# Identity on GpSimd, a smaller load of constants on ScalarE's queue, the value bias on TensorE, and a reordered front of an attention and mixture-of-experts kernel

## The chip, the cores and the metric

The kernel runs on the 8 cores of one Trainium2 chip (trn2). Each core takes one sequence of the batch; the cores don't talk to each other. The time is the device time of one execution, which is that of the slowest core, in microseconds (us), lower is better. A "span" is the time from a core's first to its last instruction.

## The reference

One transformer layer on x (8 sequences of 256 tokens, 128 channels): cross attention with 16 heads of 8 channels and a key mask, then a mixture of four gated feed-forward experts with hidden width 2730, of which each token takes two. All in float32. Cut to what matters:

```python
def layer(x, ctx, mask):
    h = layernorm(x)
    q, k, v = (heads(a @ w.T + b) for a, w, b in ((h, wq, bq), (ctx, wk, bk), (ctx, wv, bv)))
    scores = where(mask == 0, -inf, q @ k.T / sqrt(8))
    x = x + merge(softmax(scores) @ v) @ wo.T + bo
    h = layernorm(x)
    logits = h @ router_w
    weights = softmax over the top two of the four logits, zero elsewhere
    hidden = silu(h @ gate_w[e] + gate_b[e]) * (h @ up_w[e] + up_b[e])      # each expert e
    return x + sum(weights[e] * (hidden @ down_w[e] + down_b[e]) for e in range(4))
```

The rows of `x` and `ctx` are drawn at random; all biases, `bv` among them, are random too.

## The kernel before

Each engine runs its own list of instructions in order, and semaphores join the lists. The order within each list is written out by hand; no planner is involved. Five lists matter: SyncE (all loads), GpSimd, ScalarE, VectorE and TensorE.

**Front.** SyncE issues, in this order, x (`x0`), the weights of queries and keys (`w4`, slots 0 and 1), the transposed context (`ctx_sb`), a block of constants (`cst`, 128 rows of 182 floats: the 128x128 identity and 54 more columns), the first half of the mask, the values' weights (`w4`, slot 2), the second half of the mask, `bv` and `bo` (each read once for every partition), and then the experts' weights in steps. VectorE and GpSimd make the layer norm of the two x tiles (128 tokens each); TensorE transposes the tiles against the identity (`transpose_xn`, L726), VectorE copies each transpose out (`copy_xnT`, L480). ScalarE first copies the weights of queries and keys so that each of four groups g (four heads each) has its 32 columns four times (`wqk`, L318). A projection of keys (n = 1) or queries (n = 0) for group g is one product (`project`, L721). ScalarE rounds part of its rows into `qkhi` (`low_rows`, L322; it needs a scale and a bias from `cst`), and VectorE packs both parts into `qkpack` (`pack`, L465). The list `PROJ` (L40) is the order of the eight projections, and `packed(n, g)` is a projection's place in it, so that semaphore counts follow the list. The first query projection, for group 0, takes only the first token tile; the rest of it is the "late" product (L759). `keep_warm` (L730) puts products with a zero operand into TensorE's list, to keep it busy: 20 before the first projection, one in each of two gaps, and two after the scores of each of the first two units.

**Scores.** A unit is one token tile and one group, eight in all: units 0 to 3 are the first tile, 4 to 7 the second. Per unit, `by_head` (L198) multiplies the packed queries with a 0/1 column per head into `qhead`. VectorE does this for unit 0 (in two halves), GpSimd for all others (L270 and L276), each after the pack of its group. TensorE makes the scores (`score`, L763), VectorE masks them and takes the maximum (`tops`, L514: four instructions and their accumulator reads, "the first maximum" is that of unit 0), ScalarE takes the exponentials (L340), TensorE transposes the probabilities (L779) and weighs the values (L791). The mask enters as `maskb`, which GpSimd converts one half at a time (`key_bias`, L261). The values are one block of four TensorE instructions (L751, two for each half of the context); VectorE adds `bv` while it writes them to `vaug` (`make_values`, L484), and does so after the first maximum. Score products of unit 1, second half, wait for `vaug` (L772).

TensorE's list of the front, which its order binds:

```python
            keep_warm(FRONT_WARM, warm_bank)
            project(*PROJ[0])            # after weights and context
            transpose_xn(0)              # after cst
            project(*PROJ[1])
            transpose_xn(1)
            project(*PROJ[2])
            # values, project(*PROJ[3]), late, project(*PROJ[4]), scores of unit 0
```

**Rest.** After the eight units come the output projection, the second layer norm, and 44 steps of the experts (11 pairs of chunks for each of four), in which every float32 operand is split into two rounded parts (`whi`/`wlo`, `xhi`/`xlo`, `hhi`/`hlo`) and each product is made as three. The change doesn't touch them. `htail` (two small buffers that GpSimd clears in the front, L268) is used at the end of each expert.

## Time and profile before

| | |
|---|---|
| median of 3 runs | 135.89 us (135.36 to 136.22) |
| profiled execution, its own time | 136.31 us |
| its span, slowest core (core 2) | 134.5 us |
| spans of the eight cores | 132.5 to 134.5 us |
| mean granted TensorE clock of the cores | 0.987 (core 2) to 1.000 |
| busy on core 2: TensorE, ScalarE, VectorE, GpSimd | 126.8, 115.5, 100.7, 99.6 us |

The profile is of one execution; each row gives start and duration in us from the start of the core's span, the engine (PE is TensorE's products, PEld its weight loads, DVE VectorE, ACT ScalarE, POOL GpSimd, SPq SyncE's queue), the line of the kernel, output<-inputs, the shape, and in brackets how long the engine stood idle before it and what ended that. A line can be that of a helper. "Granted clock" (PEclk) is TensorE's clock as a share of 2.4 GHz. The page says that TensorE is busy for 94% of core 2's span, but a busy TensorE is not one at its peak, and the share is a mean over stages with different limits.

### The profile page before, as it was taken

What the parts mean: (1) busy time and instruction counts of PE and PEld (TensorE: products, weight loads), DVE (VectorE), ACT (ScalarE), POOL (GpSimd) and SP (SyncE); (2) the same over time, 40 slices, a digit from 0 to 9 for tenths busy, and PEclk for the clock granted to TensorE, in tenths of its full rate; (3) what the DMA queues carried; (4) which work ended last, traced back from release to release, by engine and by line L of the source; (5) the groups of instructions that cost most, each with busy time, mean ns of one, the idle gap of its engine ahead of it and who ended that gap; (6) DMA issues with size and microseconds to landing.
All of it is one profiled execution on the core that took longest, in us unless ns stands there. A gap on an engine that the chain in (4) does not pass through costs nothing.

```text
span 134.5 us, 3227 instructions; the slowest of 8 cores (132.5 to 134.5 us)
## 1 busy us (share of the span) xinstructions
PE 126.8 (94%) x1103; PEld 119.0 (89%) x1103; DVE 100.7 (75%) x286; ACT 115.5 (86%) x250; POOL 99.6 (74%) x74
## 2 busy tenths in 40 slices
PE   7995699999889999999999999999999999999990
PEld 5683588877679999999999999999999999999990
DVE  0696989996536898886867689779686876967682
ACT  4569689995559999999999999999999999999750
POOL 3444699993307999998998888999887899898200
PEclk9999779999999999999999999999999999999999
DMA  2618971344000777777459998666777666200001
GB/s 92 149 20 262 259 254 41 92 121 136 9 0 5 189 158 217 182 195 220 116 150 177 288 277 267 175 215 143 205 197 174 212 149 214 91 0 0 5 0 39
DMA packets 8800, 19.14 MB, mean 142 GB/s; under 512 B 1224, under 2 KB 3024, under 8 KB 8784
## 3 DMA queue, kind: packets, MB, share of 16 engines
q1 hardware_dynamic: 8784, 18.94, 51.1%
q8 instruction: 9, 0.15, 0.6%
q14 instruction: 7, 0.06, 0.2%
HBM read 18.80 MB, written 0.14 MB: 141 GB/s over the span
## 4 chain that ended last, share of the span: by engine, by line
PE 84%; DVE 5%; DMA 4%; SPq 2%; issue 2%; POOL 1%; ACT 0%
PE bank L906 15%; PE bank L909 15%; PE bank L907 15%; PE bank L933 8%; PE bank L926 7%; PE bank L927 7%; PE bank L787 5%; DMA bv_sb<-in_bv 4%; PE bank L803 3%; PE bank L775 3%; DVE bank L524 1%; DVE qkpack L469 1%; POOL qhead L201 1%; PE bank L937 0%; PE bank L842 0%
## 5 line engine op out<-in xcount | busy, mean ns | idle before, releaser
L289 POOL TENSOR_TENSOR wlo<-wraw,whi 128x768 fp32r<-128x768 f32 (+1 forms) x44 | 80.9, 1841 | 12.8 <-ACT whi L424 11.8
L673 DVE SCALAR_TENSOR_TENSOR bank<-bank,wbias,gact 128x256 f32<-128x256 f32 x84 | 37.3, 488 | 20.9 <-ACT gact L402 20.9
L906 PE MATMUL bank<-xhi,whi 128*128 128x256 f32 x172 | 48.7, 283 | 0.4 <-ACT xhi L367 0.4
L909 PE MATMUL bank<-xlo,whi 128*128 128x256 f32 x172 | 48.3, 281 | 0.0
L907 PE MATMUL bank<-xhi,wlo 128*128 128x256 f32 x172 | 48.2, 281 | 0.0
L402 ACT ACTIVATE gact<-bank,wbias 128x256 f32<-128x256 f32 x88 | 37.4, 483 | 3.8 <-PE bank L909 2.2
L424 ACT ACTIVATE whi<-wraw 128x768 fp32r<-128x768 f32 (+1 forms) x41 | 35.2, 858 | 0.1
L906 PEld LDWEIGHTS bank<-xhi,whi 128*128 128x128 f32 x172 | 32.3, 188 | 0.6 <-ACT xhi L367 0.6
L909 PEld LDWEIGHTS bank<-xlo,whi 128*128 128x128 f32 x172 | 32.6, 189 | 0.0
L907 PEld LDWEIGHTS bank<-xhi,wlo 128*128 128x128 f32 x172 | 32.3, 188 | 0.0
L690 DVE TENSOR_TENSOR hlo<-bank,hhi 128x512 fp32r<-128x512 f32 x40 | 27.3, 683 | 0.2
L418 ACT ACTIVATE hhi<-bank 128x512 fp32r<-128x512 f32 x40 | 24.5, 612 | 0.0
L926 PE MATMUL bank<-hhi,whi 128*128 128x256 f32 x84 | 22.0, 284 | 0.0
L927 PE MATMUL bank<-hhi,wlo 128*128 128x256 f32 x84 | 22.0, 282 | 0.0
L933 PE MATMUL bank<-hlo,whi 128*128 128x256 f32 x84 | 17.3, 283 | 0.0
L927 PEld LDWEIGHTS bank<-hhi,wlo 128*128 128x128 f32 x84 | 16.0, 190 | 0.0
L926 PEld LDWEIGHTS bank<-hhi,whi 128*128 128x128 f32 x84 | 15.8, 188 | 0.0
L347 ACT ACTIVATE prob<-bank,negtop 128x256 f32<-128x256 f32 x32 | 13.2, 481 | 0.7 <-DVE negtop L524 0.7
L524 DVE CUSTOM_DVE_ANT_0 bank<-bank,maskb 128x256 f32<-128x256 f32 x32 | 12.8, 449 | 0.6 <-PE bank L775 0.6
L933 PEld LDWEIGHTS bank<-hlo,whi 128*128 128x128 f32 x84 | 13.1, 189 | 0.0
L775 PE MATMUL bank<-qkpack,qhead 128*128 128x256 f32 x32 | 8.5, 355 | 2.6 <-DVE vaug L488 1.4
L201 POOL TENSOR_TENSOR qhead<-qkpack,cst 128x512 fp32r<-128x512 f32 x7 | 7.1, 1044 | 4.7 <-DVE qkpack L469 4.7
(123 smaller groups left out, 138.6 us busy)
## 6 DMA issues: line engine op xcount, KB each, us to landing
wraw<-in_wpair SPq DMA_DIRECT2D x40, 384.0 KB, 3.8
wraw<-in_wlast SPq DMA_DIRECT2D x4, 320.0 KB, 3.1
mixb<-shares SPq DMA_DIRECT2D x1, 512.0 KB, 7.2
mask_sb<-in_mask SPq DMA_DIRECT2D x2, 128.0 KB, 3.6
x<-in_x SPq DMA_DIRECT2D x1, 128.0 KB, 2.4
w<-in_wts SPq DMA_DIRECT2D x1, 128.0 KB, 2.3
ctx_sb<-in_ctxT SPq DMA_DIRECT2D x1, 128.0 KB, 3.2
w<-in_wts SPq DMA_DIRECT2D x2, 64.0 KB, 6.1
```

The lines of the kernel that those rows point to most:

```text
L289: pool.tensor_tensor(lo[:, 0:w], raw[:, 0:w], hi[:, 0:w].bitcast(F32), ALU.subtract).then_inc(s_w, 1)
L402: ins = act.activation(gact[m % 2][0:rows, c * S:(c + 1) * S], gate_bank[m % 2][0:rows, c * S:(c + 1) * S], ACT.Silu, bias=wbias[0:rows, e ...
L418: act.activation(hhi[m % HID_RING][:, :], up_bank[m % UP_RING][:, :], ACT.Copy).then_inc(s_hhi, 1)
L424: act.activation(whi[m % SPLIT_RING][:, 0:w], wraw[m % RAW_RING][:, 0:w], ACT.Copy).then_inc(s_wha, 1)
L673: ins = dve.scalar_tensor_tensor(out=dst, in0=src, scalar=bias, in1=gate, op0=ALU.add, op1=ALU.mult)
L690: dve.tensor_tensor(hlo[m % HID_RING][:, :], up_bank[m % UP_RING][:, :], hhi[m % HID_RING][:, :].bitcast(F32), ALU.subtract).then_inc(s_hl ...
L906: pe.matmul(dst, hi, xhi[:, :], start=True, stop=False)
L907: pe.matmul(dst, lo, xhi[:, :], start=False, stop=False)
L909: return pe.matmul(dst, hi, xlo[:, :], start=False, stop=True)
L926: pe.matmul(dst, hi[:, at[c]], high[c], start=(pair, c) == (0, 0), stop=False)
L927: pe.matmul(dst, lo[:, at[c]], high[c], start=False, stop=False)
L933: ins = pe.matmul(dst, hi[:, at[c]], low[c], start=False, stop=False)
```

## The change

- **Loads.** `cst` leaves SyncE's queue. ScalarE issues the load of its last 54 columns as the first thing in its list; the identity isn't loaded any more. `bv` is loaded as one row (`bv_row`) right behind the values' weights, ahead of the second half of the mask.
- **Identity.** GpSimd makes it with one instruction (`affine_select`) into `ident_sb`, after its first clears; TensorE waits for it (`s_ident`).
- **TensorE's front.** 19 zero products instead of 20; the first transpose comes ahead of the first key projection; `PROJ` puts the first query projection second; the second transpose comes after the third projection. The value block gets, for each half, a product of a row of ones with `bv_row`, summed into the same bank, which waits for the load.
- **ScalarE.** The copies of the weights of keys and queries are cut: group 0 of the keys, group 0 of the queries, the other groups of the keys, and after the first two roundings the other groups of the queries. ScalarE copies the values into `vaug`, after its fourth rounding.
- **VectorE.** `make_values` is gone. The front's order is both packs of group 0, half of unit 0's `by_head`, the copy of the second x tile, the other half, then the packs of group 1.
- **GpSimd.** The clears of `htail` and the second half of the mask come after the `by_head` of unit 3, ahead of that of unit 4.
- **Zero products.** Twelve instead of two after the scores of unit 1; still two after those of unit 0.

```diff
--- before.py
+++ after.py
@@ -37,9 +37,9 @@
 EPS = 1e-5
 
 
-PROJ = [(1, 0), (1, 1), (0, 0), (0, 1), (1, 2), (0, 2), (1, 3), (0, 3)]
+PROJ = [(1, 0), (0, 0), (1, 1), (0, 1), (1, 2), (0, 2), (1, 3), (0, 3)]
 DIRECT = 2
-FRONT_WARM, GAP_WARM, EARLY_WARM, TAIL_WARM = 20, 1, 2, 8
+FRONT_WARM, GAP_WARM, EARLY_WARM, TAIL_WARM = 19, 1, (2, 12), 8
 
 
 C_ID, C_LO, C_HEAD, C_GE, C_GT, C_N = 0, P, P + 2, P + 6, P + 22, P + 38
@@ -63,13 +63,14 @@
 
 
         cst = sb("cst", [P, C_ALL])
-        ident = cst[:, C_ID:C_ID + P]
+        ident_sb = sb("ident_sb", [P, P])
+        ident = ident_sb[:, :]
         w4 = sb("w4", [P, 4, P])
         wqk = sb("wqk", [P, 2, G, 4, 32])
         bqk_sb = cst[:, C_BQK:C_ALL].rearrange("p (a n g) -> p a n g", a=2, n=2)
         wo_sb = sb("wo_sb", [P, DIRECT, P])
         warm = sb("warm", [P, 1], BF16)
-        bv_sb, bo_sb = sb("bv_sb", [P, P]), sb("bo_sb", [P, P])
+        bv_row, bo_sb = sb("bv_row", [1, P]), sb("bo_sb", [P, P])
         x0 = sb("x0", [P, QT, P])
         xb = sb("xb", [P, QT, P])
         x1 = sb("x1", [P, QT, P])
@@ -154,7 +155,7 @@
         s_proj, s_v, s_vaug = sem("qk_projected"), sem("v_projected"), sem("values_made")
         s_qkhi, s_pack = sem("qk_low_rows_rounded"), sem("qk_packed")
         s_late, s_late_lo, s_late_pack = sem("late_projected"), sem("late_low_rows_rounded"), sem("late_packed")
-        s_warm = sem("warm_set")
+        s_warm, s_ident = sem("warm_set"), sem("identity_made")
         s_qhd, s_qhp = sem("qhead_made_vector"), sem("qhead_made_pool")
         s_mb, s_xb = sem("maskb_made"), sem("bias_added")
         s_sc, s_top, s_exp, s_pt = sem("scores_done"), sem("top_made"), sem("probs_made"), sem("probs_transposed")
@@ -208,12 +209,11 @@
             sp.dma_start(x0[:, :, :], x.rearrange("(t p) c -> p t c", p=P)).then_inc(s_x, 16)
             sp.dma_start(w4[:, 0:2, :], wts[:, 0:2, :]).then_inc(s_wqkv, 16)
             sp.dma_start(ctx_sb[:, :], ctxT).then_inc(s_ctx, 16)
-            sp.dma_start(cst[:, :], consts).then_inc(s_cst, 16)
             by_tile = mask.rearrange("(t p) k -> p t k", p=P)
             sp.dma_start(mask_sb[:, 0, :], by_tile[:, 0, :]).then_inc(s_mask, 16)
             sp.dma_start(w4[:, 2:3, :], wts[:, 2:3, :]).then_inc(s_wv, 16)
+            sp.dma_start(bv_row[:, :], bv.unsqueeze(0)).then_inc(s_bv, 16)
             sp.dma_start(mask_sb[:, 1, :], by_tile[:, 1, :]).then_inc(s_mask1, 16)
-            sp.dma_start(bv_sb[:, :], bv.partition_broadcast(P)).then_inc(s_bv, 16)
             sp.dma_start(bo_sb[:, :], bo.partition_broadcast(P)).then_inc(s_bo, 16)
             for m in range(STEPS):
                 if m == 2:
@@ -249,6 +249,9 @@
             pool.memset(vaug[:, :, :, DK:DK + 1], 1.0).then_inc(s_pset, 1)
             pool.memset(euler[:, :], 2.718281828459045).then_inc(s_pset, 1)
 
+            pool.affine_select(ident, one[:, :].to_broadcast([P, P]), pattern=[[-1, P]], compare_op=ALU.is_equal, fill=0.0, base=0,
+                               channel_multiplier=1).then_inc(s_ident, 1)
+
             def reciprocal_deviations(r_s, variances):
 
                 return pool.tensor_tensor(r_s, variances, expo[:, 0:variances.shape[-1]], ALU.pow)
@@ -264,14 +267,13 @@
                 pool.tensor_scalar(maskb[:, t, :], mask_sb[:, t, :], 0.0, NEG, ALU.is_equal, ALU.mult).then_inc(s_mb, 1)
 
             key_bias(0)
-            for r in range(2):
-                pool.memset(htail[r][:, :].bitcast(F32), 0.0).then_inc(s_pset, 1)
             pool.wait_ge(s_cst, 16)
             for g in range(1, G):
                 pool.wait_ge(s_pack, packed(0, g))
                 by_head(pool, g, 0, HG, 0).then_inc(s_qhp, 1)
-                if g == 1:
-                    key_bias(1)
+            for r in range(2):
+                pool.memset(htail[r][:, :].bitcast(F32), 0.0).then_inc(s_pset, 1)
+            key_bias(1)
             pool.wait_ge(s_late_pack, 1)
             for g in range(G):
                 by_head(pool, g, 0, HG, 1).then_inc(s_qhp, 1)
@@ -310,13 +312,19 @@
 
         @block.scalar
         def _(act):
+            act.dma_start(cst[:, C_LO:C_ALL], consts[:, C_LO:C_ALL]).then_inc(s_cst, 16)
             act.wait_ge(s_pset, 2)
             act.activation(preload[:, 0:1], one[:, :], ACT.Exp)
 
+            def copy_weights(n, g0, g1):
+
+                act.activation(wqk[:, n, g0:g1, :, :], w4[:, n, 32 * g0:32 * g1].rearrange("p (g c) -> p g c", c=32).unsqueeze(2)
+                               .to_broadcast([P, g1 - g0, 4, 32]), ACT.Copy).then_inc(s_wqk, 1)
+
             act.wait_ge(s_wqkv, 16)
-            for n in (1, 0):
-                act.activation(wqk[:, n, :, :, :], w4[:, n, :].rearrange("p (g c) -> p g c", g=G).unsqueeze(2)
-                               .to_broadcast([P, G, 4, 32]), ACT.Copy).then_inc(s_wqk, 1)
+            copy_weights(1, 0, 1)
+            copy_weights(0, 0, 1)
+            copy_weights(1, 1, G)
             act.wait_ge(s_cst, 16)
 
             def low_rows(n, g):
@@ -334,7 +342,16 @@
                 act.activation(qkhi[:, 0, 0, P:S], late_bank, ACT.Identity, bias=bqk_sb[:, 1, 0, 0:1],
                                scale=cst[:, C_LO:C_LO + 1]).then_inc(s_late_lo, 1)
 
-            for n, g in PROJ[0:6]:
+            low_rows(*PROJ[0])
+            low_rows(*PROJ[1])
+            copy_weights(0, 1, G)
+            for n, g in PROJ[2:4]:
+                low_rows(n, g)
+            act.wait_ge(s_v, 1)
+            act.wait_ge(s_pset, 4)
+            act.activation(vaug[:, :, :, 0:DK], v_bank[:, 0:S].rearrange("p (t h d) -> p t h d", t=QT, d=DK),
+                           ACT.Copy).then_inc(s_vaug, 1)
+            for n, g in PROJ[4:6]:
                 low_rows(n, g)
 
             def exponentials(u):
@@ -481,14 +498,6 @@
                 dve.wait_ge(s_tx, t + 1)
                 dve.tensor_copy(xnT[:, t * P:(t + 1) * P], xnT_bank[:, t * P:(t + 1) * P]).then_inc(s_xnT, 1)
 
-            def make_values():
-                dve.wait_ge(s_v, 1)
-                dve.wait_ge(s_bv, 16)
-                dve.wait_ge(s_pset, 4)
-                dve.tensor_tensor(vaug[:, :, :, 0:DK], v_bank[:, 0:S].rearrange("p (t h d) -> p t h d", t=QT, d=DK),
-                                  bv_sb[:, :].rearrange("p (h d) -> p h d", d=DK).unsqueeze(1)
-                                  .to_broadcast([P, QT, HEADS, DK]), ALU.add).then_inc(s_vaug, 1)
-
 
             dve.wait_ge(s_x, 16)
             spread_of(0, loaded_x, stat, s_stat)
@@ -497,19 +506,18 @@
             add_epsilon(0, mv, s_stat, s_var)
             aggregate(1, stat, mv, s_stat)
             add_epsilon(1, mv, s_stat, s_var)
-            for t in range(QT):
-                normalise(t, xn, loaded_x, mv, rstd, s_rstd, s_xn)
+            normalise(0, xn, loaded_x, mv, rstd, s_rstd, s_xn)
+            normalise(1, xn, loaded_x, mv, rstd, s_rstd, s_xn)
+            copy_xnT(0)
             dve.wait_ge(s_cst, 16)
-            copy_xnT(0)
             pack(*PROJ[0])
+            pack(*PROJ[1])
+            dve.wait_ge(s_pack, packed(0, 0))
+            by_head(dve, 0, 0, 2, 0).then_inc(s_qhd, 1)
             copy_xnT(1)
-            for n, g in PROJ[1:3]:
+            by_head(dve, 0, 2, 4, 0).then_inc(s_qhd, 1)
+            for n, g in PROJ[2:4]:
                 pack(n, g)
-
-            dve.wait_ge(s_pack, packed(0, 0))
-            for j in range(0, HG, 2):
-                by_head(dve, 0, j, j + 2, 0).then_inc(s_qhd, 1)
-            pack(*PROJ[3])
 
             def tops(u):
 
@@ -569,8 +577,6 @@
 
             for u in range(UNITS):
                 tops(u)
-                if u == 0:
-                    make_values()
                 if u < 2:
                     for n, g in PROJ[4 + 2 * u:6 + 2 * u]:
                         pack(n, g)
@@ -735,24 +741,29 @@
 
             pe.wait_ge(s_warm, 1)
             keep_warm(FRONT_WARM, warm_bank)
+            pe.wait_ge(s_ident, 1)
+            transpose_xn(0)
             pe.wait_ge(s_wqk, 1)
             pe.wait_ge(s_ctx, 16)
             project(*PROJ[0])
-            pe.wait_ge(s_cst, 16)
-            transpose_xn(0)
+            keep_warm(GAP_WARM, idle_bank)
+            pe.wait_ge(s_wqk, 2)
+            pe.wait_ge(s_xnT, 1)
             project(*PROJ[1])
-            keep_warm(GAP_WARM, idle_bank)
-            pe.wait_ge(s_xnT, 1)
+            pe.wait_ge(s_wqk, 3)
+            project(*PROJ[2])
             transpose_xn(1)
-            pe.wait_ge(s_wqk, 2)
-            project(*PROJ[2])
             pe.wait_ge(s_wv, 16)
             for kt in range(QT):
-                ins = pe.matmul(v_bank[:, kt * P:(kt + 1) * P], ctx_sb[:, kt * P:(kt + 1) * P], w4[:, 2, :],
-                                start=True, stop=True)
+                pe.matmul(v_bank[:, kt * P:(kt + 1) * P], ctx_sb[:, kt * P:(kt + 1) * P], w4[:, 2, :],
+                          start=True, stop=False)
+                pe.wait_ge(s_bv, 16)
+                ins = pe.matmul(v_bank[:, kt * P:(kt + 1) * P], one[0:1, :].to_broadcast([1, P]), bv_row[:, :],
+                                start=False, stop=True)
             ins.then_inc(s_v, 1)
             keep_warm(GAP_WARM, idle_bank)
             pe.wait_ge(s_xnT, 2)
+            pe.wait_ge(s_wqk, 4)
             project(*PROJ[3])
 
             pe.wait_ge(s_pack, packed(1, 0))
@@ -860,7 +871,7 @@
                     for n, g in PROJ[5:8]:
                         project(n, g)
                 if u < 2:
-                    keep_warm(EARLY_WARM, warm_bank)
+                    keep_warm(EARLY_WARM[u], warm_bank)
                 if u >= 3:
                     weigh_values(u - 3)
             for half in range(2):
```

## Rows read from the trace of the kernel before

**Rows 1.** The spans of the cores, two of the eight.

```profile
core 0: 132.5 us, clock 1.000
...
core 2: 134.5 us, clock 0.987
```

**Rows 2.** The chain that ended last, core 2, 0 to 20 us: start, length, what.

```profile
10.94 1.08 issue
```

**Rows 3.** DMA issues of core 2: tensor, count, KB, us from issue to landing.

```profile
ctx_sb<-in_ctxT SPq DMA_DIRECT2D x1, 128.0 KB, 3.2
...
cst<-in_consts SPq DMA_DIRECT2D x1, 91.0 KB, 3.4
...
bv_sb<-in_bv SPq DMA_DIRECT2D x1, 64.0 KB, 7.9
```

**Rows 4.** Core 2, busy time in a stretch; after POOL: granted clock, DMA share, GB/s.

```profile
15.20:18.80 3.60, 3.49 (x18) 3.09 (x17) 3.41 (x17) 3.01 (x8) 3.21 (x4) 0.53 0.92 291
```

**Rows 5.** Timeline of TensorE on core 2, the front.

```profile
0.88 4.37 PE L733 MATMUL bank<-warm 128*128 128x256 bf16 x20 [0.88 <-POOL warm L244]
5.09 0.67 PE L723 MATMUL bank<-ctx_sb,wqk 128*128 128x256 f32 x2
...
7.01 0.71 PE L751 MATMUL bank<-w,ctx_sb 128*128 128x128 f32 x4
...
7.67 0.60 PE L723 MATMUL bank<-xnT,wqk 128*128 128x256 f32 x2
```

**Rows 6.** Timeline of ScalarE on core 2, the front.

```profile
3.52 1.15 ACT L318 ACTIVATE wqk<-w 128x512 f32<-128x512 f32 x2 [1.30 <-DMA w<-in_wts]
5.86 1.64 ACT L327 ACTIVATE qkhi<-bank,cst 128x256 fp32r<-128x256 f32 x3 [1.20 <-PE bank L723]
```

**Rows 7.** Timeline of VectorE on core 2, the front.

```profile
4.51 0.35 DVE L459 TENSOR_SCALAR xn<-x,mv,rstd 128x128 f32<-128x128 f32 x1 [0.31 <-POOL rstd L254]
...
6.46 0.48 DVE L469 SCALAR_TENSOR_TENSOR qkpack<-bank,cst,qkhi 128x256 fp32r<-128x256 f32 x1
6.86 0.28 DVE L482 COPY xnT<-bank 128x128 f32<-128x128 f32 x1
...
7.92 0.76 DVE L201 TENSOR_TENSOR qhead<-qkpack,cst 128x256 fp32r<-128x256 f32 x2
...
9.32 0.43 DVE L524 CUSTOM_DVE_ANT_0 bank<-bank,maskb 128x256 f32<-128x256 f32 x1
```

**Rows 8.** Timeline of GpSimd on core 2, the front.

```profile
3.93 1.07 POOL L254 TENSOR_TENSOR rstd<-mv,expo 128x1 f32<-128x1 f32 x2 [2.15 <-DVE mv L455]
```

**Rows 9.** Timeline of TensorE on core 5, the first key projection.

```profile
5.83 0.67 PE L723 MATMUL bank<-ctx_sb,wqk 128*128 128x256 f32 x2 [0.60 <-DMA ctx_sb<-in_ctxT]
```

**Rows 10.** Timelines of VectorE, GpSimd and TensorE on core 0.

```profile
9.44 0.43 DVE L524 CUSTOM_DVE_ANT_0 bank<-bank,maskb 128x256 f32<-128x256 f32 x1
...
10.93 0.42 DVE L488 TENSOR_TENSOR vaug<-bank,bv_sb 128x256 f32<-128x256 f32 x1
...
7.08 0.56 POOL L268 MEMSET htail<- 128x256 f32 x2
...
10.69 1.07 POOL L264 TENSOR_SCALAR maskb<-mask_sb 128x256 bf16<-128x256 int32 x1
...
14.51 4.05 POOL L201 TENSOR_TENSOR qhead<-qkpack,cst 128x512 fp32r<-128x512 f32 x4 [1.24 <-DVE qkpack L469]
...
15.60 0.51 PE L775 MATMUL bank<-qkpack,qhead 128*128 128x256 f32 x2 [0.67 <-POOL qhead L201]
...
17.73 0.50 PE L775 MATMUL bank<-qkpack,qhead 128*128 128x256 f32 x2
...
35.94 0.39 PE L906 MATMUL bank<-xhi,whi 128*128 128x256 f32 x1 [0.37 <-ACT xhi L367]
```

**Rows 11.** SyncE's queue on core 2: issue of the context and of the values' weights.

```profile
1.71 0.42 SPq L210 DMA_DIRECT2D ctx_sb<-in_ctxT  x1
...
3.12 0.43 SPq L214 DMA_DIRECT2D w<-in_wts  x1
```

## The prediction

> **What bounds the kernel now.** I read the spans of the eight cores first: core 2 is slowest with 134.5 us, core 0 fastest with 132.5 [rows 1]. The profiled execution took 136.31 us, 1.81 more than its slowest span; the median of the three timed runs, 135.89, is 0.42 below it, so this execution was a somewhat unlucky one. The feed-forward part is not the question: on core 0 it begins at 35.94 us [rows 10] and the span ends 96.56 later, with TensorE full. What differs between cores is the front, which is what the change rewrites. On core 2 the chain of waits shows 1.08 us, from 10.94 to 12.02, in which VectorE stands before it adds the value bias [rows 2]; the load of bv took 7.9 us to land [rows 3]. After that hole TensorE's granted clock was 0.53 from 15.2 to 18.8 us, so mostly at the 1.2 GHz level [rows 4]. On core 0 bv was there in time. From the start of the first masked maximum (9.44) to the first gate product (35.94) core 0 needs 26.50 us [rows 10]; core 2 starts its first maximum at 9.32 [rows 7] and still ends 2.0 us later, so it loses about 2.1: 1.08 in the hole and about 1.0 by the clock. That is all the change can take from core 2; but the time is that of the slowest of eight cores, and the next ones are set by the front itself. The last thing to see: on core 0 TensorE is continuously busy from the score product at 15.60 on, one unit per 17.73 - 15.60 = 2.13 us [rows 10]. Whatever delays a score product from there on is not won back.
>
> **The change, part by part.** Let p be the start of the first key projection: 5.09 on core 2 [rows 5], 5.83 on core 5, which waited 0.60 for the context [rows 9].
>
> *Start.* GpSimd makes the identity inside its idle 2.15 us before 3.93 [rows 8]. The trace has no such instruction; its bounds are 0 and the 1.07 us of a 128x256 mask conversion [rows 10], and twice that is still hidden. The constants' DMA on ScalarE's queue delays the table load by one issue, 0.43 us by SyncE's [rows 11], inside ScalarE's 1.30 us wait for the weights [rows 6]: cost 0, without that cover 0.43. On SyncE's queue everything behind the context moves up one slot; that only helps the mask and the values' weights. The transpose no longer waits for 91 KB of constants, but the normalised x is ready only at 4.51 + 0.35 = 4.86 [rows 7], and the context lands at 1.71 + 3.2 = 4.9 [rows 3, 11], so p stays at 5.1 at best. One zero product fewer (4.37 / 20 = 0.22 us [rows 5]) gains nothing for the same reason. The 54 constants now run beside x, weights and context instead of behind them. Before, the 91 KB were issued one slot (0.43) after the context and took 3.4 instead of 3.2 us [rows 3], so they landed 0.63 behind it. The new 27 KB, in 128 rows of 216 bytes, cost the context between 0 and 0.63; by bytes it is 0.2, which I take.
>
> The Trainium skill (DMA: Bandwidth & Descriptors, Issuing engines are not separate DMA queues) says that loads issued by ScalarE and by SyncE run on the same 16 engines and interleave, and that a second issuing engine saves issue time alone. The same page's Specifications want at least 512 bytes per transfer for line rate, with a read-modify-write below. By these two rules the small rows would cost the context the upper bound rather than the share by bytes; no row here shows rows of 216 bytes in front.
>
> *From p to the first maximum.* Before, the copy of the second x tile comes right behind the first key pack, at 6.86, and the second query projection starts at 7.67 = p + 2.58 [rows 5, 7]. Now VectorE does both packs of group 0 and half the head products before that copy, while TensorE's queue still holds the second query projection, the late one and a key projection ahead of the first score. Worked out: key pack at 6.46 = p + 1.37 [rows 7]; ScalarE rounds key and then query rows from 5.86, 1.64 / 3 = 0.55 each [rows 6], so the query is ready at p + 1.87; its pack lies between a 128-wide copy (0.28) and a 256-wide pack (0.48) [rows 7], say 0.36: p + 2.23; half the head products, 0.76 / 2 [rows 7]: p + 2.61; two semaphores, 0.08 in all (the gaps between such rows are 0.03 to 0.05); the copy, 0.28: p + 2.97 = 8.06 on core 2. From there to the maximum the order is as before, 9.32 - 7.67 = 1.65 us. The first maximum thus starts at p + 4.62 instead of p + 4.23: **+0.39** on a core whose loads were in time.
>
> The last of the four weight copies (three groups, under the 0.58 of a whole one [rows 6]) follows the query rounding and is done by p + 2.45, before the second query projection wants it. The value block gets four more TensorE instructions for bv. The four there took 0.71 [rows 5], so four more cost 0.44 to 0.71. Values' weights were there by 7.01 [rows 5] and are now issued a slot earlier, some 6.5: 6.6 + 0.5 + 0.5 + 0.1 for the zero product is 7.7, against the 8.06 above. Hidden, with 0.3 to spare; at the upper bound, and with the weights no earlier, up to 0.4 late.
>
> *First maximum to the gate.* VectorE loses the value addition, 0.42 long [rows 10], 0.34 with the overlap of 0.08 of neighbouring rows (6.46 + 0.48 against 6.86 [rows 7]): **-0.34**, as it lies between the maximum and the packs that feed GpSimd. ScalarE's copy in its place, some 0.55 by its other rows of that size [rows 6], delays the roundings of groups 1 and 2, which VectorE wants only after the 1.5 us of the first maximum: hidden, else 0.5.
>
> GpSimd: the second mask conversion (1.07, at 10.69) and the two clears (0.56, at 7.08) stood in its waits [rows 10]. They now stand between the head product of group 3 (14.51) and the first of the second tile, which were neighbours: four in 4.05, 1.01 each. That first one was done at 14.51 + 2.02 = 16.53 and used at 17.73 [rows 10]: 1.20 of slack against 1.63 of work. **+0.43**, in the stretch where TensorE is full. The three products behind it have 2.13 us per unit and need 1.01.
>
> Twelve zero products instead of two after the second unit's scores: ten more at 0.11 (half of the 0.22 above) are 1.1 us at the full level, 2.2 at the lower one, ahead of the third unit's scores. TensorE waits there for GpSimd anyhow, and 0.67 again before 15.60 [rows 10]. Cost 0; at the lower level some 0.5. They fill the hole behind which core 2's clock fell [rows 4].
>
> **Sum.** p + 4.62 + 26.50 - 0.34 + 0.43 + 96.56 = p + 127.77. With core 5's p of 5.83, a core that waited for its context, and 0.2 for the constants, the span is 133.8, and with 1.81 outside it **135.6 us**: 0.7 below the profiled run, 0.3 (0.2%) below the median. The disturbed core gains its 2.1 us and is no longer last; ordinary cores lose about half a microsecond, since the front is longer by 0.39 and GpSimd's two jobs leave their cover.
>
> **Rivals.**
> - *The loads come sooner, and GpSimd's jobs stay covered.* Then every core runs as the best: 5.09 + 127.77 - 0.43 = 132.43, so 134.2 us. For: 64 KB of constants and the 128 rows of bv leave the queues. Against: the context stands ahead of both and holds core 5 [rows 9], and 1.63 us doesn't fit 1.20. Chance 0.17.
> - *bv blocks TensorE's queue* (slower). The addition waited late, on VectorE; the products wait near 7.4 (8.06 less 0.6), with all projections and scores queued behind. Issued near 3.12, the slot of the values' weights [rows 11], bv must land in 4.3 us. Context and constants take 3.2 and 3.4, bv took 7.9 [rows 3]. At 7.9 it comes at 11.0, 3.6 late; on core 2 that is 5.09 + 127.77 + 3.6 = 136.5, so 138.3 us. Against: one row instead of 128. Chance 0.13.
> - *Another latecomer takes core 2's place.* Of eight cores one is late by something else each time; the three runs spread over 0.86, and half of that on top is 136.0 us. Chance 0.14.
> - *The constants in front cost the upper bound*, 0.63 instead of 0.2: 136.0 us. Chance 0.10. The rules from the Trainium skill's page DMA: Bandwidth & Descriptors, quoted above, speak for it.
> - The forecast: 0.46.
>
> **How the numbers follow.** About 1% (1.36 us) is what a measurement of this kernel can tell from no change. Faster than 134.53: the first rival, 0.16 (a little of it stays above). Slower than 137.25: the second, 0.13. The rest, 0.71, is within 1%. The range runs from the first rival's 134.2 to 136.6, which takes in the third and fourth and the open 0.4 to 0.5 of the bias products or the zero products on top; it leaves out the blocked queue.
>
> **What would show it.** In the changed kernel: no VectorE wait for bv; the second query projection near p + 3 and the first maximum near p + 4.6; GpSimd's clears and mask conversion between its third and fourth head product of the loop, and a TensorE wait of about 0.4 us for GpSimd at the fifth unit's first score; granted clock 1.00 from 11 to 20 us on all cores. I'm wrong if the second query projection starts by p + 2.6 (front not longer), if TensorE doesn't wait at the fifth unit, or if it waits for bv.

## The result, and the profile after

The change made the kernel slower by 0.9%: 136.33 us against 135.26 (medians of 20 executions each), ratio 1.0093 (95% interval 1.0065 to 1.012). The forecast was 135.6, below the times shown of before; the movement has the other sign. The profiled execution after took 135.88 us, with spans of 133.4 to 134.1. Executions over 1.5% longer than the fastest of their kernel, or with one half of the chip at a lower clock, are left out of every ratio, and runs e9, e11 to e14 and e17 had so few others that only their traces are used.

The spans after, two of the eight (core 5 is the slowest), to be compared with [rows 1]:

```profile
core 2: 133.8 us, clock 0.999
...
core 5: 134.1 us, clock 0.996
```

Core 2's hole is gone, as forecast: its loads (tensor, count, KB, us to landing; [rows 3]) no longer hold 128 copies of bv, and from 15.2 to 18.8 us its granted clock is 1.00 where it was 0.53 [rows 4].

```profile
ctx_sb<-in_ctxT SPq DMA_DIRECT2D x1, 128.0 KB, 3.4
...
cst<-in_consts ACTq DMA_DIRECT2D x1, 27.0 KB, 2.5
```

```profile
15.20:18.80 3.60, 2.82 (x34) 2.14 (x32) 3.60 (x20) 3.60 (x11) 3.40 (x5) 1.00 0.75 261
```

But all eight cores are now nearly as late as that one had been. TensorE on core 3 after (timeline; start, length), a core whose loads came in time, is to be compared with [rows 5] and [rows 10]:

```profile
5.23 0.30 PE L734 MATMUL bank<-ident_sb,xn 128*128 128x128 f32 x1 [0.29 <-DVE xn L476]
5.50 0.67 PE L729 MATMUL bank<-ctx_sb,wqk 128*128 128x256 f32 x2
...
6.89 0.39 PE L758 MATMUL bank<-w,ctx_sb 128*128 128x128 f32 x2
7.20 0.48 PE L761 MATMUL bank<-bv_row,one 1*128 1x128 f32 x2
7.62 0.49 PE L758 MATMUL bank<-w,ctx_sb 128*128 128x128 f32 x2
8.03 0.48 PE L761 MATMUL bank<-bv_row,one 1*128 1x128 f32 x2
8.45 0.28 PE L739 MATMUL bank<-warm 128*128 128x256 bf16 x1
8.57 0.60 PE L729 MATMUL bank<-xnT,wqk 128*128 128x256 f32 x2
...
18.59 0.51 PE L786 MATMUL bank<-qkpack,qhead 128*128 128x256 f32 x2 [0.36 <-POOL qhead L202]
...
36.79 0.38 PE L917 MATMUL bank<-xhi,whi 128*128 128x256 f32 x1 [0.36 <-ACT xhi L384]
```

The value block lasts from 6.89 to 8.45, 1.56 us (core 2 before: 7.01 to about 7.55). The second query projection starts at p + 3.07 without any wait in its row: it stands in the queue behind the block. VectorE on the same core [rows 7]:

```profile
6.96 0.74 DVE L486 SCALAR_TENSOR_TENSOR qkpack<-bank,cst,qkhi 128x256 fp32r<-128x256 f32 x2 [1.09 <-ACT qkhi L335]
7.74 0.42 DVE L202 TENSOR_TENSOR qhead<-qkpack,cst 128x256 fp32r<-128x256 f32 x1
8.08 0.28 DVE L499 COPY xnT<-bank 128x128 f32<-128x128 f32 x1
8.28 0.42 DVE L202 TENSOR_TENSOR qhead<-qkpack,cst 128x256 fp32r<-128x256 f32 x1
...
9.80 0.48 DVE L486 SCALAR_TENSOR_TENSOR qkpack<-bank,cst,qkhi 128x256 fp32r<-128x256 f32 x1 [0.71 <-ACT qkhi L335]
10.21 0.43 DVE L532 CUSTOM_DVE_ANT_0 bank<-bank,maskb 128x256 f32<-128x256 f32 x1
```

The copy of the second x tile ends at 8.36 and the first maximum starts at 10.21 = p + 4.71. From there to the gate product it is 36.79 - 10.21 = 26.58 (26.50 before), on all eight cores within 0.01. GpSimd on core 3 [rows 8, 10] has the identity and the moved jobs:

```profile
1.88 0.29 POOL L252 TENSOR_SCALAR_AFFINE_SELECT ident_sb<-one 128x128 f32<-128x128 f32 x1
...
14.94 1.04 POOL L202 TENSOR_TENSOR qhead<-qkpack,cst 128x512 fp32r<-128x512 f32 x1 [1.24 <-DVE qkpack L486]
15.92 0.56 POOL L275 MEMSET htail<- 128x256 f32 x2
16.45 1.07 POOL L267 TENSOR_SCALAR maskb<-mask_sb 128x256 bf16<-128x256 int32 x1
17.49 4.05 POOL L202 TENSOR_TENSOR qhead<-qkpack,cst 128x512 fp32r<-128x512 f32 x4
```

With p for the start of a core's first key projection, the means over the eight cores, before and after, are: p 5.52 and 5.60, first maximum p + 4.24 and p + 4.98, the way to the gate product 26.50 (six of the eight cores before) and 26.58. So an ordinary core loses 0.08 + 0.74 + 0.08 = 0.9 us. And in 5 of the 18 comparable executions after, one core ends at 135.6 to 135.8 us with every other at 134.9 or below; those are the times of 137.4 to 137.6. The two that the ratio leaves out, 138.45 and 140.41 us, have such cores as well, at 135.7 to 138.7 with mean granted clocks of 0.985 or more. So a late core is there in 7 of 20 executions, and the ratio holds only a part of its cost.

### The profile page after: what moved, and what is told of

It is laid out like the page before. It is cut to its first block, busy times and chain, and to the rows that moved or that the text cites. A ratio compares the mean times of both kernels' runs of the same rounds, so it can differ in the third digit from the quotient of the medians.

```text
span 134.1 us, 3258 instructions; the slowest of 8 cores (133.4 to 134.1 us)
## 1 busy us (share of the span) xinstructions
PE 127.5 (95%) x1116; PEld 119.5 (89%) x1116; DVE 100.0 (75%) x285; ACT 115.2 (86%) x253; POOL 99.8 (74%) x75
## 4 chain that ended last, share of the span: by engine, by line
PE 85%; DVE 6%; POOL 3%; DMA 2%; issue 2%; ACT 1%
PE bank L917 16%; PE bank L920 15%; PE bank L918 15%; PE bank L944 8%; PE bank L937 7%; PE bank L938 7%; PE bank L798 4%; PE bank L814 3%; DMA x<-in_x 2%; PE bank L786 2%; DVE bank L532 1%; DVE qkpack L486 1%; PE bank L729 1%; POOL qhead L202 1%; POOL rstd L257 1%
## 5 line engine op out<-in xcount | busy, mean ns | idle before, releaser
L798 PE MATMUL bank<-ident_sb,prob 128*128 128x128 f32 x64 | 9.5, 274 | 0.0
```

## The experiments

Theory A: the value block (products of one row among products of 128) holds TensorE's queue. Theory B: VectorE's new order holds it. Beside them stand GpSimd's jobs, the load of the constants in front, and whatever makes single cores late.

**e1, without the bias products** (bv is then missing from the values).

```diff
-                pe.matmul(v_bank[:, kt * P:(kt + 1) * P], ctx_sb[:, kt * P:(kt + 1) * P], w4[:, 2, :],
-                          start=True, stop=False)
-                pe.wait_ge(s_bv, 16)
-                ins = pe.matmul(v_bank[...], one[0:1, :].to_broadcast([1, P]), bv_row[:, :], start=False, stop=True)
+                ins = pe.matmul(v_bank[:, kt * P:(kt + 1) * P], ctx_sb[:, kt * P:(kt + 1) * P], w4[:, 2, :],
+                                start=True, stop=True)
```

> The changed kernel without the two bias products on TensorE (bv is then left out of the values). Theory A, TensorE's queue is too long: the value block shrinks from 1.55 to 1.7 us to about 0.55, the second query projection starts when VectorE has copied the second x tile, p + 2.95 to 3.0, instead of p + 3.1 to 3.8, and the cores end 0.2 to 0.7 us earlier; the slowest, 0.2 to 0.3, so about 136.0 us where the changed kernel has 136.3. Theory B, VectorE's order and the late start alone: the second query projection stays where it is, and so does the time, 136.3. If single cores that end near 135.7 us are due to a late bv in TensorE's queue, none is left here.

136.11 us, ratio 1.0096 (1.0062 to 1.0131): no gain. TensorE on core 1 of this run:

```profile
5.93 0.65 PE L730 MATMUL bank<-ctx_sb,wqk 128*128 128x256 f32 x2
...
7.41 0.61 PE L759 MATMUL bank<-w,ctx_sb 128*128 128x128 f32 x4
7.86 0.27 PE L740 MATMUL bank<-warm 128*128 128x256 bf16 x1
8.82 0.70 PE L730 MATMUL bank<-xnT,wqk 128*128 128x256 f32 x2 [0.69 <-DVE xnT L500]
```

The block is 0.45, and now the query projection waits 0.69 us for VectorE's copy, at p + 2.89; the first maximum starts at p + 4.64 (4.63 to 4.66 on five cores). That is theory B with the price forecast (p + 4.62). The products cost what is on top of it: 0.07 on cores such as core 3 above (p + 4.71). On cores 2, 4 and 7 of the changed kernel more comes on top, since the block waits for the values' weights; core 7 has the longest wait:

```profile
5.37 0.67 PE L729 MATMUL bank<-ctx_sb,wqk 128*128 128x256 f32 x2
...
7.23 0.49 PE L758 MATMUL bank<-w,ctx_sb 128*128 128x128 f32 x2 [0.29 <-DMA w<-in_wts]
...
9.01 0.60 PE L729 MATMUL bank<-xnT,wqk 128*128 128x256 f32 x2
```

Its block starts at p + 1.86 instead of p + 1.39 and its first maximum at p + 5.29; cores 2 and 4 have p + 5.15 and p + 5.05. By these rows a block of 0.45 from p + 1.86 would have ended ahead of the copy. The times of e1 don't show any of this. In its profiled execution x came later (p 5.5 to 6.4, mean 5.92); whether that held for the others is open.

**e2, bias products of 128 rows** (a cleared tile whose first row is bv).

```diff
-                ins = pe.matmul(v_bank[...], one[0:1, :].to_broadcast([1, P]), bv_row[:, :], start=False, stop=True)
+                ins = pe.matmul(v_bank[...], one[:, :].to_broadcast([P, P]), bv_rows[:, :], start=False, stop=True)
```

> The changed kernel, its bias products made with 128 rows (bv in the first row, zeros below) instead of one row. Theory A1, the switch between products of 128 rows and of 1 row is what costs (0.42 us per pair instead of 0.22): block about 1.0 us, second query projection at p + 2.95 to 3.0 as without bias products, 136.0 us. Theory A2, four more instructions cost that whatever their shape: block 1.6 us, 136.3 us.

136.06 us, ratio 1.0079 (1.0041 to 1.0118). TensorE on core 1:

```profile
6.90 0.39 PE L760 MATMUL bank<-w,ctx_sb 128*128 128x128 f32 x2
7.12 0.39 PE L763 MATMUL bank<-bv_rows,one 128*128 128x128 f32 x2
7.34 0.39 PE L760 MATMUL bank<-w,ctx_sb 128*128 128x128 f32 x2
7.57 0.39 PE L763 MATMUL bank<-bv_rows,one 128*128 128x128 f32 x2
...
8.42 0.70 PE L731 MATMUL bank<-xnT,wqk 128*128 128x256 f32 x2 [0.36 <-DVE xnT L501]
```

Start to start 0.22 where the one-row pairs of the changed kernel take 0.42. In the rows of the weight loads (PEld) each pair's first load starts 0.10 to 0.11 ahead of its product here, and together with it there (7.20, 7.61, 8.03 on core 3). The block is 0.89 here, 0.45 without the products and 1.56 in the changed kernel: 0.44 is the four more instructions, 0.67 the change of shape. The projection behind it again waits for the copy.

**e3, GpSimd's jobs back** (the clears and the second mask conversion where they were before).

```diff
+            for r in range(2):
+                pool.memset(htail[r][:, :].bitcast(F32), 0.0).then_inc(s_pset, 1)
             pool.wait_ge(s_cst, 16)
             for g in range(1, G):
                 pool.wait_ge(s_pack, packed(0, g))
                 by_head(pool, g, 0, HG, 0).then_inc(s_qhp, 1)
-            for r in range(2):
-                pool.memset(htail[r][:, :].bitcast(F32), 0.0).then_inc(s_pset, 1)
-            key_bias(1)
+                if g == 1:
+                    key_bias(1)
```

> The changed kernel with GpSimd's two clears and second mask conversion back in its earlier waits. Theory: TensorE's wait of 0.36 to 0.43 us for GpSimd at the fifth unit goes and nothing takes its place, since TensorE is full from there to the gate: from the first maximum to the first gate product 26.15 instead of 26.58 us, 135.9 us. Rival: VectorE or ScalarE is then late at the fifth unit, the stretch stays at 26.5, 136.3 us.

135.75 us, ratio 1.0048 (1.0024 to 1.0071). TensorE on core 3: the fifth unit's first score has no wait, and the gate product follows the first maximum (10.05) by 26.14; 26.14 to 26.16 on all cores. The move cost 0.43 to 0.44, as forecast.

```profile
17.99 0.51 PE L787 MATMUL bank<-qkpack,qhead 128*128 128x256 f32 x2
...
36.19 0.39 PE L918 MATMUL bank<-xhi,whi 128*128 128x256 f32 x1 [0.37 <-ACT xhi L385]
```

**e5, the constants back on SyncE's queue**, behind the context (54 columns, nothing else changed).

```diff
-            act.dma_start(cst[:, C_LO:C_ALL], consts[:, C_LO:C_ALL]).then_inc(s_cst, 16)
...
             sp.dma_start(ctx_sb[:, :], ctxT).then_inc(s_ctx, 16)
+            sp.dma_start(cst[:, C_LO:C_ALL], consts[:, C_LO:C_ALL]).then_inc(s_cst, 16)
```

> Only the load of the 54 constants moves: from ScalarE's queue, where it runs ahead of everything, to SyncE's queue behind the context. Theory C (the load in front delays x, and with it the first transpose and the first key projection, by 0.1 to 0.3 us): x is there at 3.2 on the mean instead of 3.45, the first key projection starts at 5.4 instead of 5.6 on the mean, and the ratio to before falls from 1.009 to about 1.007. Rival (the start is spread by the loads' own variation and the constants are not it): x and the first key projection stay at 3.45 and 5.6 on the mean, the ratio stays at 1.009. In both, first maximum to gate product stays at 26.58.

135.7 us, ratio 1.0065 (1.004 to 1.0091). Mean over the cores of one profile each: x is used from 3.17 instead of 3.45, p is 5.43 instead of 5.60. That is theory C, 0.2 to 0.3 us; the ratio points the same way, though its interval overlaps that of the change.

**e4 and e6, VectorE's order.** Both have the second transpose right behind the first key projection, into a bank of its own, and its copy ahead of the packs; e4 has GpSimd's jobs back, bias products of 128 rows and the value block behind the first scores; e6 is e1 with the early copy (without bv, too).

```diff
             copy_xnT(0)
+            copy_xnT(1)
             dve.wait_ge(s_cst, 16)
             pack(*PROJ[0])
             pack(*PROJ[1])
             dve.wait_ge(s_pack, packed(0, 0))
             by_head(dve, 0, 0, 2, 0).then_inc(s_qhd, 1)
-            copy_xnT(1)
```

> The changed kernel with 128-row bias products, GpSimd's jobs back, the second x transpose right behind the first key projection and its copy ahead of the packs (in a bank of its own), and the value block moved behind the third query projection. If the two causes (value block ahead of the second query projection, GpSimd's jobs) and VectorE's order are what the front costs: first maximum at p + 3.9 instead of p + 4.7 to 5.3, 26.15 us from there to the first gate product, so p + 126.6, with p = 5.85 a span of 132.5 and 134.3 us, below both kernels. Rival: the late value block delays ScalarE's copy and with it the exponentials, 0.5 us given back, 134.8; or p itself, set by x, is what the slowest core has, and it stays near 135.3.

> Leaves bv out of the values (that part of the computation is missing) as the run without the products did, and in addition undoes VectorE's order: the second transpose right behind the first key projection into a bank of its own, its copy ahead of both packs. Theory B (the order on VectorE holds the second query projection): that projection starts at p + 2.3 instead of p + 2.9, the first maximum at p + 4.0 instead of p + 4.63, and the ratio falls from 1.0096 to about 1.005. Rival A (the value block or the weight copies on ScalarE hold it): it stays within 0.2 of p + 2.9 and the ratio within 0.002 of 1.0096. First maximum to gate product 26.58 in both, from GpSimd's two jobs.

e4: 135.2 us, ratio 1.0014 (0.9965 to 1.0063), first maximum at p + 3.95 on six cores, but 26.65 from there where e3 has 26.15. As its rival said, the late value block takes 0.5 back: on core 3 ScalarE copies the values late, so the first exponentials start 1.73 us behind the first maximum (1.02 in e9), and VectorE waits 0.40 us for the second unit's scores, which stand behind the block.

e6: first maximum at p + 3.94 to 4.04 on five cores, so the 0.65 us of theory B are there. Its ratio of 1.0096 (1.0068 to 1.0124), from three executions, doesn't show them, because in each of these one or two cores are late. TensorE on core 2 of the profiled one, a core in time:

```profile
5.36 0.67 PE L730 MATMUL bank<-ctx_sb,wqk 128*128 128x256 f32 x2
...
7.60 0.67 PE L730 MATMUL bank<-xnT,wqk 128*128 128x256 f32 x2 [0.17 <-ACT wqk L322]
```

In the same execution core 3 waits 1.86 us for the values' weights, and on core 1 every product up to 9.5 us takes about twice as long.

```profile
9.15 0.71 PE L758 MATMUL bank<-w,ctx_sb 128*128 128x128 f32 x4 [1.86 <-DMA w<-in_wts]
```

**e12, e15 and e16: what makes a core late.** e12 and e16 are the changed kernel with the values' weights and bv issued ahead of the mask; e15 has 22 zero products in front instead of 19.

```diff
+            sp.dma_start(w4[:, 2:3, :], wts[:, 2:3, :]).then_inc(s_wv, 16)
+            sp.dma_start(bv_row[:, :], bv.unsqueeze(0)).then_inc(s_bv, 16)
             sp.dma_start(mask_sb[:, 0, :], by_tile[:, 0, :]).then_inc(s_mask, 16)
```

> The changed kernel with two loads moved: the values' weights and the row of bv are issued ahead of the first half of the mask instead of behind it. Theory (the executions of 137 us come from a late landing of one of the two, which holds TensorE's queue): no execution with a core over 135, times 135.4 to 136.2, ratio about 1.006. Rival (the latecomers come from the context, x or TensorE's low level in the front): one execution in three still has a core at 135 to 136, ratio about 1.009. In both, first maximum at p + 4.7 to 5.3 and 26.58 from there.

> The changed kernel with the values' weights and the row of bv ahead of the first half of the mask, as in run e12. Theory (late value loads make the executions of 137 us): no core above 135, times 135.4 to 136.2, ratio about 1.006. Rival (the level, or the context): one execution in three still has a core at 135.5 to 136, ratio about 1.009.

> The changed kernel with 22 zero products in front instead of 19, which covers the gap ahead of the first transpose up to 5.85 us where they run at 0.22 each. Theory (the executions of 137 us come from a gap that keeps TensorE at its lower level): no core above 135.2 in any execution, ordinary cores up to 0.3 us later, median 135.9 to 136.3. Rival (late value weights or context make them): one execution in three still has a core at 135.5 to 136.

The earlier loads take the smaller delay away: with them the first maximum comes at p + 4.71 to 4.85 on every core whose first key projection took 0.75 or less (seven cores of e12, five of e16), and no value block waits for its weights. The late cores stay (e3's two longest executions, 138.49 and 138.56, have one too, at 136.8). e16: 135.96 us, ratio 1.0073 (1.0016 to 1.0129), and still 3 of 12 executions have a core at 135.5 to 136.0. The profile caught one, core 3 with 135.5 us. Its TensorE:

```profile
0.94 4.24 PE L739 MATMUL bank<-warm 128*128 128x256 bf16 x19 [0.94 <-POOL warm L244]
5.82 0.45 PE L734 MATMUL bank<-ident_sb,xn 128*128 128x128 f32 x1 [0.64 <-DVE xn L476]
6.06 1.07 PE L729 MATMUL bank<-ctx_sb,wqk 128*128 128x256 f32 x2
...
7.56 1.06 PE L729 MATMUL bank<-ctx_sb,wqk 128*128 128x256 f32 x2
...
10.71 0.60 PE L729 MATMUL bank<-xnT,wqk 128*128 128x256 f32 x2
```

All 19 zero products took 0.22 each, then TensorE stood 0.64 us waiting for the normalised x (x landed at 3.9), and the two key projections take 1.07 and 1.06 where most cores have 0.65 and 0.60. By these lengths TensorE is at the lower of its two levels, 1.2 instead of 2.4 GHz, up to some 9.8 us. The first maximum is at 12.35 = p + 6.29. The granted clock reads 1.00 in that stretch, so the level is read from the lengths of products only (same view as [rows 4]):

```profile
5.80:10.60 4.80, 4.78 (x18) 3.56 (x19) 2.73 (x8) 1.98 (x4) 1.09 (x2) 1.00 0.23 56
```

Core 4 of e12 shows the same behind a wait of 0.43 for the context, and core 1 of e6 behind 0.62 for x. The three are the only cores of all the profiles of this case whose second key projection is that long, and all three had both: zero products at 0.22 to their end, and a gap of 0.43 us or more behind them. But 14 cores of the profiles had both, and on the other eleven the second key projection took 0.60, on core 2 of e1 behind a gap of 0.90. So the gap goes with the low level here, but by itself it doesn't make it; what decides is open.

e15, with the gap covered on most cores (in its profile cores 4 and 7 still wait 0.60 and 0.41 us for the context), had no core above 134.8 in nine executions. It gained nothing in the median, 136.21 us, ratio 1.0074 (1.0047 to 1.0102), as the first transpose then waits for zero products on ordinary cores. Nine executions are few against 7 of 20, and none of the changed kernel's own late cores was traced: that TensorE's level makes them fits in size (e16) and is not settled. Late values' weights (e6, core 3) can make a core late as well.

**e7 to e11, e13, e14, e17 and e18: without the parts that cost.** In these kernels bv leaves the front: as the weights of a row sum to one, it passes through the output projection once.

```diff
+                    pe.matmul(warm_bank[:, 0:P], ident, bo_sb[:, :], start=True, stop=False)
+                    pe.matmul(warm_bank[:, 0:P], bv_col[:, :].to_broadcast([P, P]), w4[:, 3, :],
+                              start=False, stop=True).then_inc(s_bb, 1)
...
+                    act.activation(bo_bv[:, :], warm_bank[:, 0:P], ACT.Copy).then_inc(s_bo_bv, 1)
```

With GpSimd's jobs back, the early copy and the constants on SyncE's queue that is e7. In e8 the first key projection stands ahead of the first transpose again; e9, e13 and e17 are e7 with the values' weights ahead of the mask; e10, e14 and e18 are e7 with the short value block behind the first unit's scores; e11 is the kernel before with bv moved this way alone.

> Full computation. GpSimd's jobs back, constants behind the context on SyncE's queue, second copy early, and bv taken out of the front altogether: since the weights of a row sum to one, bv goes through the output projection once, as two products after the scores of the second unit that make bo + bv wo, copied by ScalarE. The value block is back to 0.55 us and stands in TensorE's hole ahead of the second query projection. If the four terms are what they were measured to be: first maximum at p + 3.95, 26.15 from there to the gate product, p as in the run with the constants on SyncE's queue, so 0.6 us under before at the same p: ratio 0.995 to 0.998. Rival (ScalarE's value copy or the new wait of TensorE for ScalarE after the second unit is late): 26.15 becomes 26.5 or more and the ratio is 1.0 or above.

> Full computation. As the run before it, and the first key projection again ahead of the first transpose, as in the kernel before the change. If the start is held by x (transpose first) rather than by the context: p falls from 5.4 to 5.1 to 5.3 on the mean, the first maximum comes at p + 4.1, and the ratio is 0.002 below that of the run with the transpose first. If the context is what lands last, p does not move and the transpose behind it makes the first maximum 0.2 to 0.4 later: ratio 0.002 above it.

> Full computation. The kernel with bv at the output (run e7) and one load moved: the values' weights are issued ahead of the first half of the mask. Theory (in single executions one core is about 1 us behind the others because its values' weights land late and hold TensorE's queue): the value block starts at p + 1.3 on all eight cores without a wait for that load, spans 131.7 to 132.8 us with no core above 133.3, ratio 0.995 to 0.997. Rival (the latecomers come from the context, from x or from TensorE's level in the front): single cores at 133.5 to 134.5 remain, ratio 0.998 to 1.0. Against both: the mask, now later, would make the first maximum wait for GpSimd's conversion.

> Full computation. The kernel with bv at the output (run e7), but the value block, 0.5 us without the bias products, stands behind the scores of the first unit and one query projection, and ScalarE copies the values after its sixth rounding. Theory (late values cost 0.5 us in the reordered front of run e4 because the block of 0.9 us delayed the scores of the second unit): 26.15 from the first maximum to the gate product now, and a late load of the values' weights is harmless; first maximum at p + 3.95; ratio 0.995 to 0.997. Rival (ScalarE's copy behind six roundings is what was late): 26.4 to 26.7, ratio 0.999 to 1.001.

> Full computation, on the kernel before the change: only bv is taken out of the front (two products after the second unit's scores make bo + bv wo, ScalarE copies the values after its third rounding, VectorE's addition is gone). Front, loads of the constants and GpSimd's jobs as before. Theory (the addition is worth 0.34 us on every core, and the late landing of bv on one core is what its slower executions are): 26.50 becomes 26.16 on all cores, the first maximum stays at p + 4.2, no VectorE wait of about 1 us after it, and the ratio is 0.995 to 0.998. Rival (GpSimd or TensorE takes the place of the addition): 26.4 to 26.5 and a ratio of 0.999 to 1.001.

> Full computation, the kernel of runs e10 and e14 again: first maximum at p + 3.95, 26.38 from there, 134.5 to 134.8 us, ratio 0.996 to 0.998 and 0.2 us above the run before it. Rival: the run before it suffers from late value weights, then this one is equal or faster.

e7: 26.15 from the first maximum to the gate product, first maximum at p + 3.94 to 3.99 on cores at the higher level, ratio 0.9979 (0.9949 to 1.001), not told from before. e8: p is 5.36 on the mean instead of 5.26 and TensorE waits for the context, so x was not what held it; ratio 1.0038 (1.0003 to 1.0073). e10: 26.38, as its rival said: ScalarE's copy of the values ahead of the first exponentials costs 0.23 (on core 3 they start 1.28 us behind the first maximum, in e9 1.02). Its ratio is 0.9957 (0.9908 to 1.0007), and again as e18, beside more executions of before, **134.72 us, ratio 0.9954 (0.992 to 0.9989)**, half a per cent below the kernel before. TensorE on core 0 of e18: the query projection starts at p + 2.17, behind ScalarE's weight copy and no longer behind VectorE or the block.

```profile
5.11 0.60 PE L731 MATMUL bank<-ctx_sb,wqk 128*128 128x256 f32 x2
...
7.28 0.67 PE L731 MATMUL bank<-xnT,wqk 128*128 128x256 f32 x2 [0.53 <-ACT wqk L323]
...
9.34 0.61 PE L867 MATMUL bank<-w,ctx_sb 128*128 128x128 f32 x4
...
11.57 0.39 PE L879 MATMUL bank<-w,bv_col 128*128 128x128 f32 x2
```

e13 and e17 gave no ratio and e9 an unclear one, 1.0988; on cores 2 to 5 of e9 the way to the gate is 26.15 to 26.16 and spans are 132.0 to 132.6. e11's trace has 26.17 to 26.24 on cores 0, 1, 4 and 5 (26.50 before): the addition was worth about 0.3. e14 repeated e10's way with 26.38 to 26.40.

## Why the prediction was wrong

**The step that failed is the base.** The prediction says that the disturbed core "gains its 2.1 us and is no longer last" and "ordinary cores lose about half a microsecond", and sets the first against the second. The first came true; the second held in sign and was 0.9. But the time of before was taken from an execution with such a core (136.31, median of three 135.89). Over 20 executions the median is 135.26, and of the 43 comparable executions of before that stand beside the experiments with the spans of their cores, two have a core at 134.5 or more: usually no core ends so late, an ordinary one is last, and it only loses. The prediction's own terms on an ordinary core, +0.39 - 0.34 + 0.43 + 0.2, are +0.68, so 135.9 from 135.26; it called the run unlucky and still used it.

The sum came near the profiled execution (135.6 against 135.88) in part by luck, as two errors offset each other: on core 5, the slowest, p is 5.86 where 6.03 was summed, and the first maximum comes at p + 5.09 where 4.62 was.

**Start.** Identity: 0.29 us, hidden, cost 0 as forecast. Constants in front: 0.2 taken for the context; in e5, without them in front, the context lands 3.4 us after its issue instead of 3.6 on the mean, x is 0.28 and p 0.17 earlier. The Trainium skill's rules quoted in the prediction (DMA: Bandwidth & Descriptors, Specifications and Issuing engines are not separate DMA queues) pointed to up to 0.63; the measured cost is nearer to the share by bytes. Too early: the normalised x was to be ready at 4.86, and the first transpose, which waits for it, starts at 5.15 to 5.70. The prediction gives TensorE's wait there no price of its own; three cores of the variants stayed at the lower level for some 4 us behind a wait for x or the context.

**To the first maximum.** VectorE's order cost +0.40, forecast +0.39 (e1: p + 4.64). The value block was mis-sized: 0.44 to 0.71 more was forecast, "hidden, with 0.3 to spare", and it is 1.1 more, because a one-row product between products of 128 rows takes 0.42 and not 0.22 (e2); at one shape it would have been 0.44. The values' weights, forecast for "some 6.5", came so late on three cores that the block starts at 6.92 to 7.25. The rest of the +0.74, as a mean over the eight cores and reckoned from the p + 4.71 of core 3: 0.07 from the block on a core in time, 0.17 from cores 2, 4 and 7, whose values' weights were late, and 0.09 from cores 0 and 5, whose first key projection took 1.02 and 1.05.

**To the gate.** -0.34 and +0.43 gave 26.59, measured 26.58; the GpSimd part undone alone, 26.15 (e3). The wait at the fifth unit is 0.36, forecast about 0.4. The twelve zero products cost nothing (26.14 to 26.16 with them in e3, 26.15 to 26.16 without them in e7), and the granted clock is 1.00 from 11 to 20 us.

**Rivals.** No core waits for bv in TensorE's queue in the profile after; three wait for the values' weights, which stand just ahead of it. Another latecomer did take core 2's place, at +1.7 us in 5 of 18 comparable executions, and not by half of the spread. In e16's profile its like is at TensorE's lower level; for the changed kernel itself that cause is inferred.

## What to carry to other kernels

Before subtracting a disturbed core's loss, ask how often it is there: with eight cores and one profile, count from the typical slowest core and add the disturbance by its share of the executions. A block placed in an engine's queue must be sized with its shapes and against all that stands behind it. And a new wait early in TensorE's list can cost more than its length, if the engine has not reached its higher level by then (three of 14 cores here).

## What the runs showed of the hardware

- Pairs of products of one row (1x128) alternating with pairs of 128 rows start 0.42 us apart, pairs of one shape 0.22 (the changed kernel against e2).
- On three of 14 cores with a gap of 0.43 us or more behind zero products that all ran at 0.22, products took up to twice as long until some 9.5 to 10.0 us (the second key projection took 1.06 instead of 0.60) while the granted clock read 1.00; core 3 of e16 ended about 1.8 us behind the others.
- The identity of 128x128 took GpSimd 0.29 us.
